# A two-layer transformer on one core: the last layer's 16 experts, from all rows weighted to the chosen experts' rows only

## The diff under test

Routed rows are no longer computed for all experts. Two shares (batches 0 to 2, and batch 3) each have a table of rows in HBM with a region for each expert. VectorE counts each token's place in its four experts' regions (steps I, J); GpSimd scatters the normalised rows there (U), one indirect transfer for 128 rows and one choice. The occupied part of the regions is worked through in tiles of 128 rows (T0 to T4); the number of tiles is that of the worst case. Expert number and first row of each tile come from a table (H, K) by a register load, on TensorE for the weights and on SyncE for the rows. Results go back over the rows; GpSimd gathers four of them per token (A), and VectorE sums them with the weights and the shared expert's result (Y2). GpSimd also fills both tables with zeros during the first layer. The shared expert keeps the former scheme, 3 tiles for each chunk.

```diff
+NT = (E0 * I0 // P, -(-SH1 // P))
...
+SHARES = ((0, 1, 2), (3,))
+CAPS = tuple(len(bs) * SEQ for bs in SHARES)
+SHARE_TILES = tuple((CHOSEN * cap + E1 * (P - 1)) // P for cap in CAPS)
+SHARE_OF = [p for p, bs in enumerate(SHARES) for _ in bs]
+SHARE_AT = (0, SHARE_TILES[0], sum(SHARE_TILES))
...
+SHARED_FIRST = ((0, 3), (3, 6), (6, 8))
+XGS, YTS = 6, 4
...
+                for q in range(CT):
+                    former = ("A", 1, c, q - 1) if q else ("A", 1, c - 1, CT - 1)
+                    add(("A", 1, c, q), (("T4", SHARE_AT[SHARE_OF[c // 2] + 1] - 1), 12), *([(former, 0)] if c or q else []),
+                        *([(("Y2", 1, c - 2, 0), 0)] if c >= 2 else []))
+                add(("Y2", m, c, 0), (("Y1", m, c), 8), (("A", 1, c, CT - 1), 50), *([(("Y2", m, c - 1, 5), 0)] if c else []))
...
+            if m and n < len(SHARES):
+                t0, t1 = SHARE_AT[n:n + 2]
+                until([(("Y0", 1, c1 - 1), 0), (("K", 1, SHARES[n][-1]), 8)] + [(("U", 1, b, KT - 1), 16) for b in SHARES[n]])
+                for j in range(t0, t0 + XGS):
+                    emit(("T0", j))
+                for i in range(t0 - 3, t1):
+                    for k, j in ((1, i + 3), (2, i + 2), (3, i + 1), (4, i)):
+                        if t0 <= j < t1:
+                            emit((f"T{k}", j))
+                            if k == 1 and j + XGS < t1:
+                                emit(("T0", j + XGS))
+                    free[0] = max(free[0], now) + 3
+                    background()
+                    now += 8
     while queue:
...
+                if kind == "T0":
+                    j, (p, n) = step[1], share(step[1])
+                    if n == 0:
+                        sp.wait_ge(table_set, p + 1)
+                        sp.wait_ge(scored, len(TB.exps))
+                        for b in SHARES[p]:
+                            sp.wait_ge(scattered[b], 16 * KT * CHOSEN)
+                    if j >= XGS:
+                        sp.wait_ge(x_turned, j - XGS + 1)
+                    rows_of[j] = sp.value_load(TAB[0:1, p, 1, n:n + 1], min_val=0, max_val=SHARE_ROWS[p] - P)
+                    sp.dma_start(XG[j % XGS], XS[p][bass.ds(rows_of[j], P), :]).then_inc(xg_in[j % XGS], 16)
+                if kind == "T4":
+                    j, (p, n) = step[1], share(step[1])
+                    sp.wait_ge(yt_copied, j + 1)
+                    sp.dma_start(XS[p][bass.ds(rows_of.pop(j), P), :], YT[j % YTS]).then_inc(ys_out[j % YTS], 16)
...
+            def scatter(b, n):
+
+                p, t = SHARE_OF[b], b * KT + n
+                if n == 0:
+                    pool.wait_ge(index_set, b + 1)
+                for k in range(CHOSEN):
+                    pool.indirect_dma_start(XS[p][:, :], bass.IndirectOffsetOnAxis(IDX[:, t, k:k + 1], 0), XN3[:, t, :], None)\
+                        .then_inc(scattered[b], 16)
+
+            def gather(c, q):
+
+                p, t = SHARE_OF[c // 2], c * CT + q
+                if q == 0:
+                    if c >= 2:
+                        pool.wait_ge(combined, c - 1)
+                    for k in range(YTS):
+                        pool.wait_ge(ys_out[k], 16 * len(range(k, SHARE_AT[p + 1], YTS)))
+                for k in range(CHOSEN):
+                    pool.indirect_dma_start(GA[c % 2][:, q, k, :], None, XS[p][:, :], bass.IndirectOffsetOnAxis(IDX[:, t, k:k + 1], 0))\
+                        .then_inc(gathered[c], 16)
+
+            def zero(n):
+                p, n = (0, n) if n < SHARE_ROWS[0] // ZERO_ROWS else (1, n - SHARE_ROWS[0] // ZERO_ROWS)
+                rows = XS[p][n * ZERO_ROWS:(n + 1) * ZERO_ROWS, :].rearrange("(p r) c -> p (r c)", p=P)
+                pool.dma_start(rows, WT[:, 0:ZERO_ROWS]).then_inc(zeroed, 16)
...
+                    n, rest = divmod(step[2] - 40, 8)
+                    if rest == 0 and 0 <= n < ZEROS and step[1] == 0:
+                        if n == 0:
+                            pool.wait_ge(zeros_set, 1)
+                        zero(n)
+                    if step[2] == PHASES[1][0] - SLOTS[2]:
+                        pool.wait_ge(zeroed, 16 * ZEROS)
+                if kind == "U":
+                    scatter(step[2], step[3])
+                if kind == "A":
+                    gather(step[2], step[3])
...
+                if kind == "T1":
+                    j = step[1]
+                    act.wait_ge(x_turned, j + 1)
+                    if j >= 2:
+                        act.wait_ge(gu_done, j - 1)
+                    act.activation(XTT[j % 2], PS[:, j % 2, 0:P], ACT.Copy).then_inc(xt_copied, 1)
+                if kind == "T2":
+                    j = step[1]
+                    act.wait_ge(gu_done, j + 1)
+                    if j >= 2:
+                        act.wait_ge(h_turned, j - 1)
+                    act.activation(HE[j % 2], PS[:, 2 + j % 2, 0:I1], ACT.Silu).then_inc(silu_done, 1)
+                if kind == "T4":
+                    j = step[1]
+                    act.wait_ge(y_done, j + 1)
+                    if j >= YTS:
+                        act.wait_ge(ys_out[j % YTS], 16 * (j // YTS))
+                    act.activation(YT[j % YTS], PS[:, 6, 0:P], ACT.Copy).then_inc(yt_copied, 1)
...
+            expert_of = {}
+
+            def expert_rows(k, j):
+
+                p, n = share(j)
+                if k == 1:
+                    if n == 0:
+                        pe.wait_ge(gated, NT[1] * SHARED_FIRST[p][1])
+                        pe.wait_ge(y_copied[1], SHARED_FIRST[p][1])
+                        pe.wait_ge(table_set, p + 1)
+                    pe.wait_ge(xg_in[j % XGS], 16 * (j // XGS + 1))
+                    if j >= 2:
+                        pe.wait_ge(xt_copied, j - 1)
+                    pe.transpose(PS[:, j % 2, 0:P], XG[j % XGS], w["ident"][:, :]).then_inc(x_turned, 1)
+                if k == 2:
+                    expert_of[j] = pe.value_load(TAB[0:1, p, 0, n:n + 1], min_val=0, max_val=E1 - 1)
+                    pe.wait_ge(xt_copied, j + 1)
+                    if j >= 2:
+                        pe.wait_ge(h_done, j - 1)
+                    pe.matmul(PS[:, 2 + j % 2, 0:2 * I1], XTT[j % 2], MW[:, bass.ds(expert_of[j] * (2 * I1), 2 * I1)],
+                              start=True, stop=True).then_inc(gu_done, 1)
+                if k == 3:
+                    pe.wait_ge(h_done, j + 1)
+                    if j >= 2:
+                        pe.wait_ge(ht_copied, j - 1)
+                    for h in range(2):
+                        last = pe.transpose(PS[0:HALF, 4 + j % 2, h * P:(h + 1) * P], HE[j % 2][:, h * HALF:(h + 1) * HALF],
+                                            w["ident"][:, :])
+                    last.then_inc(h_turned, 1)
+                if k == 4:
+                    if j == 0:
+                        pe.wait_ge(down_in, 16)
+                    pe.wait_ge(ht_copied, j + 1)
+                    if j:
+                        pe.wait_ge(yt_copied, j)
+                    for h in range(2):
+                        last = pe.matmul(PS[:, 6, 0:P], HT[j % 2][:, h * P:(h + 1) * P],
+                                         DOWN[:, bass.ds(expert_of[j] * (2 * P) + h * P, P)], start=(h == 0), stop=(h == 1))
+                    last.then_inc(y_done, 1)
+                    del expert_of[j]
...
+                if kind == "J":
+                    pe.wait_ge(prefix_set, COUNT[step])
+                    bg_begin(step)
+                    pe.matmul(PS[:, BG, 0:BT * E1], w["tri"][:, :], RK[:, :, :].rearrange("p t e -> p (t e)"), start=True, stop=False)
+                    pe.matmul(PS[:, BG, 0:BT * E1], w["ones"][:, :], PX[:, 0:BT, :].rearrange("p t e -> p (t e)"),
+                              start=False, stop=True)
+                    pe.matmul(PS[:, BG, BT * E1:(BT + 1) * E1], w["ones"][:, :], PX[:, BT, :], start=True, stop=True)\
+                      .then_inc(filled, 1)
+                if kind == "K":
+                    pe.wait_ge(tile_rows_set, COUNT[step])
+                    bg_begin(step)
+                    pe.transpose(PS[0:1, BG, 0:P], ROW[:, 0:1], w["ident"][:, :])
+                    pe.transpose(PS[0:1, BG, P:2 * P], ROW[:, 1:2], w["ident"][:, :]).then_inc(filled, 1)
...
+            def places(b):
+
+                p = SHARE_OF[b]
+                mask = RK[:, :, :]
+                cm, a, q = [RA[:, k * BT * E1:(k + 1) * BT * E1].rearrange("p (t e) -> p t e", t=BT) for k in range(3)]
+                src, d = mask, 1
+                for dst in (a, q, a, cm):
+                    v.tensor_copy(dst[:, :, 0:d], src[:, :, 0:d])
+                    step_done(v.tensor_tensor(dst[:, :, d:E1], src[:, :, d:E1], src[:, :, 0:E1 - d], ALU.add))
+                    src, d = dst, 2 * d
+                step_done(v.tensor_tensor(cm, cm, mask, ALU.mult))
+                yield
+                for k in range(CHOSEN):
+                    v.scalar_tensor_tensor(a, cm, float(k + 1), SC2[:, :, :], ALU.is_equal, ALU.mult)
```

(144 more changed lines are left out.)

126 lines of the change are left out of this document (86 added, 40 removed).

## What the kernel has to compute

```python
def _L1_ffn_ref(hidden_states, gate_w, gate_bias, gate_proj, up_proj, down_proj, ...):
    E, K, H, I, NS = 16, 4, 128, 176, 2
    x = hidden_states.reshape(-1, H)
    topk_idx, topk_w = _gate(x, gate_w, gate_bias)          # 4 experts of each token, their weights
    combine_w = (jax.nn.one_hot(topk_idx, E) * topk_w[..., None]).sum(1)
    g = jnp.einsum('th,eih->tei', x, gate_proj)
    u = jnp.einsum('th,eih->tei', x, up_proj)
    act = jax.nn.silu(g) * u
    y = jnp.einsum('tei,ehi,te->th', act, down_proj, combine_w)
    sg, su = x @ shared_gate_w.T, x @ shared_up_w.T
    return y + jax.nn.silu(sg) * su @ shared_down_w.T
...
x = x + _layernorm(_L0_attn_ref(_layernorm(x), ...))
x = x + _layernorm(_L0_ffn_ref(_layernorm(x), ...))      # 8 experts, 2 chosen
x = x + _layernorm(_L1_attn_ref(_layernorm(x), ...))     # causal
x = x + _layernorm(_L1_ffn_ref(_layernorm(x), ...))
```

## Baseline

| | |
|---|---|
| median of 3 runs | 2146.51 us (2144.14 to 2147.01) |
| the profiled execution | 2146.87 us, span 2145.1 us |
| TensorE, products | 1929.7 us busy, 90% of the span |
| ScalarE | 1468.1 us, 68% |
| VectorE | 898.8 us, 42% |
| GpSimd | 523.8 us, 24%; its causal masks 80.7 us, 649 ns each |
| chain that ended last | TensorE 53%, ScalarE 24% |

### Its profile

One profiled execution on the slowest core, in us unless ns is written; L12 is line 12 of the kernel. 1 busy time (PEld: TensorE's weight loads), 2 busy tenths in 40 slices (PEclk: granted clock), 3 DMA queues, 4 the chain that ended last, 5 costly groups with the idle time before them and its releaser, 6 DMA issues.

```text
span 2145.1 us, 29616 instructions
## 1 busy us (share of the span) xinstructions
PE 1929.7 (90%) x11228; PEld 659.9 (31%) x11228; DVE 898.8 (42%) x2618; ACT 1468.1 (68%) x1437; POOL 523.8 (24%) x560
## 2 busy tenths in 40 slices
PE   4888898898888888889989987898899999999998
PEld 1222222222212121213434432233224444444443
DVE  4244443222201010102677773566566653444433
ACT  3999999999999999996444457898782222222221
POOL 1122121111100000000041324423324444444443
PEclk9999999999999999999999989999999999999999
DMA  4322222111111010100022223312500000000000
GB/s 125 102 64 61 58 61 53 43 51 44 50 31 29 25 31 25 29 23 1 0 85 77 74 68 126 110 61 90 182 17 0 0 5 5 5 5 5 6 0 10
DMA packets 84643, 98.67 MB, mean 46 GB/s; under 512 B 8800, under 2 KB 67424, under 8 KB 83808
## 3 DMA queue, kind: packets, MB, share of 16 engines
q1 hardware_dynamic: 84448, 96.06, 15.3%
HBM read 60.38 MB, written 35.65 MB: 45 GB/s over the span
## 4 chain that ended last, share of the span: by engine, by line
PE 53%; ACT 24%; issue 11%; DVE 9%; DMA 1%; POOL 1%; SPq 0%; DVEq 0%; ACTq 0%; POOLq 0%
ACT PR L692 23%; PE PS L903 12%; PE PS L867 10%; PE PS L886 8%; PE PS L887 8%; PE PS L847 5%; PE PS L881 4%; PE PS L788 2%; PE PS L948 2%; DMA QG<-q_rows 1%; DVE PR L1364 1%; DVE YN L1055 1%; DVE TMP L1047 1%; DVE OSB L1102 1%; PE PS L954 1%
## 5 line engine op out<-in xcount | busy, mean ns | idle before, releaser
L692 ACT ACTIVATE PR<-PS 128x1536 f32<-128x1536 f32 (+1 forms) x972 | 1195.3, 1407 | 73.4 <-PE PS L847 72.2
L867 PE MATMUL PS<-PR,VG 128*32 128x512 f32 (+3 forms) x5632 | 709.7, 583 | 20.8 <-POOL PR L654 11.4
L847 PE MATMUL PS<-QG,KG 32*128 32x512 bf16 (+4 forms) x2816 | 374.5, 375 | 129.7 <-ACT PR L692 100.7
L761 ACT ACTIVATE PR<-PS 128x512 f32<-128x512 f32 x200 | 119.3, 597 | 393.2 <-PE PS L887 393.2
L903 PE MATMUL PS<-PR,MW 128*128 128x512 f32 x656 | 337.6, 597 | 14.7 <-DVE PR L1364 14.7
L682 POOL TENSOR_TENSOR PR<-PR,WT 128x512 f32<-128x512 f32 x176 | 229.4, 1304 | 287.5 <-DVE PR L1366 287.4
L847 PEld LDWEIGHTS PS<-QG,KG 32*128 32x128 bf16 (+1 forms) x2816 | 94.7, 92 | 664.2 <-ACT PR L692 541.5
L1366 DVE TENSOR_TENSOR PR<-PR,PS 128x512 f32<-128x512 f32 x200 | 137.4, 687 | 272.7 <-ACT PR L761 270.8
L886 PE MATMUL PS<-MT,MW 128*128 128x512 f32 x400 | 204.6, 593 | 1.7 <-DVE OSB L1102 1.1
L1102 DVE COPY OSB<-PS 128x512 f32<-128x512 f32 x32 | 22.1, 692 | 437.2 <-PE PS L867 437.2
L887 PE MATMUL PS<-MT,MW 128*128 128x512 f32 x400 | 204.2, 592 | 0.0
(11 more groups left out here) (148 smaller groups left out, 1249.4 us busy)
## 6 DMA issues: line engine op xcount, KB each, us to landing
KG<-k_rows SPq DMA_DIRECT2D x64, 256.0 KB, 3.1
KG<-k_rows SPq DMA_DIRECT2D x32, 512.0 KB, 3.8
QG<-q_rows SPq DMA_DIRECT2D x64, 128.0 KB, 3.4
QG<-q_rows SPq DMA_DIRECT2D x32, 256.0 KB, 5.0
q_rows<-PT SPq DMA_DIRECT2D x16, 192.0 KB, 2.8
k_rows<-PT SPq DMA_DIRECT2D x16, 192.0 KB, 2.8
q_rows<-PT SPq DMA_DIRECT2D x24, 128.0 KB, 2.4
k_rows<-PT SPq DMA_DIRECT2D x24, 128.0 KB, 2.4
```

Of the source, the lines that this page charges most:

```text
L692: act.activation(PR[:, at:at + n, :], PS[:, bank:bank + n, :], ACT.Exp, scale=LAYERS[a].scale).then_inc(exped, 1)
L761: act.activation(h, PS[:, 2 * (i % 2), :], ACT.Silu).then_inc(act_done[1], 1)
L847: last = pe.matmul(PS[:, slot(e) + n, col:col + CHUNK - off], KG[k][r0:r0 + rows, h // L.hps, kt * P:(kt + 1) * P], QG[k][r0:r0 + rows, h ...
L867: last = pe.matmul(PS[32 * h:32 * h + 32, ACC, off:CHUNK], VG[:, v, kt, h, :], PR[:, (TB.at[u] + h) % RINGS[a], col:col + CHUNK - off], st ...
```

## Measured

The kernel needs nearly the same time, 0.36% less.

| | before | after |
|---|---|---|
| median | 2144.77 us of 9 runs | 2137.67 us of 9 runs |
| ratio after/before | | 0.9964, 95% interval 0.9953 to 0.9975 |
| the profiled execution | 2146.87 us, span 2145.1 us | 2135.85 us, span 2134.1 us |
| first product of the last stage's experts | 1609.9 us | 1651.2 us |
| from there to the span's end | 535 us | 483 us |

The kernel is 7 us faster, where about 45 were forecast. The stage is 52 us shorter, but it starts 41 us later.

A forecast was written before the change was run, and what follows sets the result against it. The prediction took TensorE to bound the last stage and summed 2146.5 - 98 (TensorE's gain) + 20 (delay ahead) + 30 (gathers at the end) to about 2100 us, with 2020 to 2185 us as the range.

The forecast's parts named there:

- The gain on TensorE: Last stage: 62 us of shared steps and 158 tiles at 2.25 us replace 516 us, gaining 516 - 418 = 98 us.
- The delay ahead of the stage: Before the last stage: scatters among the causal masks and VectorE's routing work may delay it by about 20 us.
- 96 of 128 scatters: Before the last stage: these scatters were to fall among the causal masks of the attention.
- 96 gathers: Second share: 96 of 128 gathers, 125 us, were to fit beside its tiles.
- the slower alternative: After the first share: 1.9 us issues and VectorE's stalls make 128 gathers take 243 us; about 2170 us; slower 0.29.
- The end: After the second share: last 32 gathers, 42 us, with only about 15 us of shared steps as cover, add about 30 us.
- The issue time of an indirect transfer: GpSimd's transfers: estimated at 1.3 us per issue, taken from its pass, as no row showed an indirect one.

## Looking back

### Why the forecast of 2100 us had the side right and the size wrong

The main cause: what brings the rows to the experts and back, 256 indirect transfers that GpSimd issues one after the other at 1.26 us each, with VectorE's in-order counting and summing beside them, stands on the path in four places and takes back nearly all that TensorE gained: 178 of 189 us in the profiled executions. With three of four scatters left out the kernel took 2084.68 us instead of 2137.67; with three of four gathers and additions left out, 2078.90; with three of four scatters and gathers, 2061.25. These cuts show 53 and 59 us of the 178; all three at once were not run.

- **The gain on TensorE was put too low.** The forecast put a tile at 2.25 us: 1.65 us of products, 0.3 for the register load, 0.3 for hand-offs. The first share's 111 tiles took 188 us, 1.69 each. On average, from start to start, a transpose took 0.11 us (three in a tile), the gate and up product 0.69 (put at 0.59) and a down product 0.22 (two in a tile): 1.47 us. Of the load and the hand-offs a gap of 0.17 us a tile was left, where 0.6 were allowed: the gate and up product, ahead of which the program loads the expert's number, began on average 0.28 us after the transpose of the rows instead of 0.11. The first tiles were slower and make up the rest. With that pace, the shared expert's steps of 27, 25 and 16 us, 158 tiles at 1.69 us and the 11 us that stood at the end before make 346 us, where the stage had 535: 189 us to gain, not 98.
- **The delay ahead of the stage was named but too small.** The forecast allowed 20 us for scatters among the causal masks and for routing. The stage started 41 us later. With a quarter of the scatters 37 of these went, and the waits of TensorE's products for masks fell from 36.4 us to 12.7 (11.4 before the change). From the first mask to the start of the stage TensorE's products were also busy for less time, 284 us instead of 298, at a granted clock of 0.95 instead of 0.90. The first mask already came 4 us late, 1278.0 us instead of 1273.6, ahead of any scatter; whether the zero fill of the tables does that wasn't tried.
- **The wait before the first tile was missing from the sum.** Of the losses left out this is the largest. The forecast took 96 of 128 scatters as lying beside the attention. Only 64 did: the indices of batch 2 were ready at 1693.4 us, 42 us after the stage had begun, because VectorE makes them behind the shared expert's steps. Its 32 transfers then took 40 us, and TensorE had nearly nothing from 1678 to 1738 us. Moving batch 2 to the second share brought the first tile 41 us forward, to 1697.1 us; a quarter of the scatters shortened this wait only by 20, as batch 3's routing, ahead of the first tile in the common order, then ended last.
- **The second share was held to cost what its tiles cost.** The forecast let 96 gathers run beside it and gave a stall of VectorE only to the slower alternative. The 47 tiles took 124 us instead of 79: VectorE, in order, waits for a chunk's gathers and sums them for 4.7 us, and meanwhile no tile goes on. With three of four gathers left out, the second share together with the three chunks of the shared expert ahead of it fell from 149 to 140 us; with three of four additions left out, to 144; with both, to 112. Each limit hid the other.
- **The end.** The forecast added 30 us. Behind the last tile there are 59 us; less 16 of the shared expert's steps and the 11 that stood there before, 32 us. The last 32 gathers do stand there, one after the other for 40 us, so this step held. The issue time of an indirect transfer was put at 1.3 us, and it is 1.26; the 1.3 came from another kind of GpSimd instruction, so that it fitted was luck.

In sum: 189 us gained, less 60 before the first tile, 45 in the second share and 32 at the end, is 52 us by which the stage is shorter; less the 41 of the later start it is 11 us between the profiled spans, and 7 between the medians. In the forecast's 98 - 20 - 30 = 48 us the gain is 91 us too small, the delay ahead 21, the end 2, and the wait before the first tile and the stalls of the second share, 105 us together, are put at nothing. The gain that was missed and the losses that were missed nearly cancel, so the right side is in part luck.

### What to carry to other kernels

When work is made sparse, put the transport of the rows in the same sum as the products: number of indirect transfers times the issue time of one, here 256 x 1.26 = 323 us on one engine, and ask of each group of them what runs beside it and what waits behind it. The last group before the first tile and the last group after the last tile have nothing beside them, and making the shares more even moved most of the cost from the one to the other here: 41 us less ahead, 41 more behind, 10 us gained in all. If cutting one of two suspects changes little, cut both before acquitting either.

### What the runs showed of the hardware

An indirect transfer of 128 rows of 512 bytes keeps GpSimd 0.96 us (scatter) or 0.94 us (gather) at the median and 1.72 us at most, with 0.30 us to the next; the rows have landed a median of 2.2 us (scatter) and 2.5 us (gather) after the issue. The record of the last gather is 0.94 us long, and VectorE can begin only 2.55 us after its start. The Trainium skill, Perfetto Trace Analysis, section "Per-engine timelines", says that the profile's end of such an instruction is the end of the making of descriptors, not of the data's movement; this trace agrees, with these numbers.

TensorE's clock adds to the price of the waits. In the wait before the first tile, where it was busy for 9.8 of 60 us, the granted clock averaged 0.54 of full speed, near the lower of its two levels (1.2 of 2.4 GHz), and the first tile's gate and up product took 1.54 us in the chain against 0.85 us eight microseconds later. In the second share the average was 0.83, and TensorE needed 88.7 us for what it did in 79.6 us at 1.00 once gathers and additions were cut (both 1951 us to the last tile):

```profile
1951.00:2040.00 89.00, 79.58 (x431) 53.08 (x430) 70.33 (x276) 36.62 (x141) 15.08 (x16) 1.00 0.33 92
```

A weight picked by a register cost TensorE little: the load of the expert's number takes 0.30 us on its queue, and the gap ahead of the product that uses it was 0.17 us on average in the first share. Whether the load makes that gap is not shown; no run picks the weights without it.
